# Attention over an image: normalising the next batch's x in half tiles

### What is the reference?

```python
def _gn(v, G=32, eps=1e-5):                       # group norm over 24 channels x 1024 positions
    g = v.reshape(B_, G, C_ // G, H_, W_)
    m = jnp.mean(g, axis=(2, 3, 4), keepdims=True)
    s = jnp.var(g, axis=(2, 3, 4), keepdims=True)
    return ((g - m) / jnp.sqrt(s + eps)).reshape(v.shape)

def attention(x):                                 # 12 heads of 64
    xs = x.reshape(b, c, s).transpose(0, 2, 1)
    q, k, v = jnp.split(xs @ in_proj_w.T + in_proj_b, 3, axis=-1)
    scores = jnp.einsum('bhqd,bhkd->bhqk', q, k) / jnp.sqrt(jnp.float32(64))
    out = jnp.einsum('bhqk,bhkd->bhqd', softmax(scores), v)
    return out @ out_proj_w.T + out_proj_b

y = x + attention(_gn(x))
```

### Which lines change?

The next batch's x is handled in 12 pieces of 128x512, k = 0 to 11: piece k is tile k % 6, the first 512 positions for k below 6 and the second 512 after. The low parts (VectorE) are made in the steps that LOW gives, the high parts one step earlier and the centring two steps earlier, both on ScalarE; the first two pieces are centred in the last step of the pair before. The buffer xs now holds six half tiles, and piece k + 6 is loaded over piece k when the low part of k has been made. The chains wait for the pieces of their own half. The high parts of the first half wait only for the last pair's own q and k chain over the first half, no longer for both. The first batch of all is handled as before.

```diff
--- before.py
+++ after.py
@@ -35,6 +35,11 @@
 
     MAXES = {2: (0,), 3: (1, 2), 4: (3, 4), 5: (5, 6), 6: (7,)}
     OUTS = CT * NH
+
+
+    LOW = {1: (0, 1), 2: (2, 3), 3: (4,), 5: (5,), 6: (6, 7), 7: (8, 9), 8: (10, 11)}
+    HIGH = {g - 1: ks for g, ks in LOW.items()}
+    CENTRE = {g - 2: ks for g, ks in LOW.items()}
     PH = 3
     CONSTS = 16 * (1 + 3 * PAIRS)
     assert S == NH * HALF and NH == 2 and D * 2 == P and CT == 6 and PART == len(STAT_STEPS) and KT * P == S
@@ -187,7 +192,7 @@
         wqk_in = sem("wqk_in")
         w1_in = sem("w1_in")
         w2_in = sem("w2_in")
-        xs_in = [sem(f"xs_in{i}") for i in range(3)]
+        xs_in = [sem(f"xs_in{i}") for i in range(CT)]
         part_in = sem("part_in")
         xr_in = [sem(f"xr_in{i}") for i in range(2)]
         stored = [sem(f"stored{i}") for i in range(2)]
@@ -269,8 +274,16 @@
         def flat(t):
             return t[:].rearrange("p j n -> p (j n)")
 
-        def x_slot(b, j):
-            return xs[:, j % 3, :] if b else work[:, j, :]
+
+        def x_slot(b, k):
+            return xs[:, k % CT // 2, half_of(k % 2)] if b else work[:, k, :]
+
+        def x_place(t, b, k):
+            return t[:, k % CT, half_of(k // CT)] if b else t[:, k, :]
+
+        def x_count(b, k):
+
+            return CT + (b - 1) * OUTS + k + 1 if b else k + 1
 
 
 
@@ -291,8 +304,10 @@
 
         @block.sync
         def _(sp):
-            def load_slot(b, j):
-                sp.dma_start(xs[:, j % 3, :], x_dram[b, :, j, :]).then_inc(xs_in[j % 3], 16)
+            def load_slot(b, k):
+                if k >= CT:
+                    sp.wait_ge(x_lo, x_count(b, k - CT))
+                sp.dma_start(x_slot(b, k), x_dram[b, :, k % CT, half_of(k // CT)]).then_inc(xs_in[k % CT], 16)
 
             def load_raw(u):
                 name, n, h = units[u]
@@ -400,14 +415,13 @@
                         sp.dma_start(spare[j], x_dram[b, :, j, half_of(0)]).then_inc(tail_x_in[0], 16)
 
                 if tail and n + 1 < N:
-                    for j in (3, 4):
-                        sp.wait_ge(x_lo, (b + 1) * CT + j - 2)
-                        load_slot(b + 1, j)
+                    for k in range(CT, CT + 4):
+                        load_slot(b + 1, k)
                 if b and tail:
                     store(0, outs[0])
                 if tail and n + 1 < N:
-                    sp.wait_ge(x_lo, (b + 1) * CT + 3)
-                    load_slot(b + 1, 5)
+                    for k in range(CT + 4, OUTS):
+                        load_slot(b + 1, k)
                 if n + 1 < PAIRS:
                     next_unit(unit_no["qk", n + 1, 0])
 
@@ -443,10 +457,10 @@
                         load_o(b, 1, slice(0, PAIRS - 1), tail_o[1], tail_o_in)
                 if b + 1 < B and pair == PARTS:
                     sp.wait_ge(stats_done, CT + (b + 1) * PARTS)
-                    for j in range(3):
-                        load_slot(b + 1, j)
+                    for k in range(CT):
+                        load_slot(b + 1, k)
                 if b + 1 < B and pair < PARTS:
-                    sp.wait_ge(x_lo, (b + 1) * CT)
+                    sp.wait_ge(x_lo, x_count(b, OUTS - 1) if b else CT)
                     sp.wait_ge(stats_done, CT + b * PARTS + pair)
                     src = x_dram[b + 1].rearrange("p j s -> p (j s)")[:, pair * PART * HALF:(pair + 1) * PART * HALF]
                     sp.dma_start(xs[:].rearrange("p r s -> p (r s)")[:, 0:PART * HALF], src).then_inc(part_in, 16)
@@ -571,19 +585,20 @@
             def centre(b, j):
                 act.wait_ge(mean_read, b + 1)
                 if b:
-                    act.wait_ge(xs_in[j % 3], 16 * (2 * (b - 1) + j // 3 + 1))
+                    act.wait_ge(xs_in[j % CT], 16 * (2 * (b - 1) + j // CT + 1))
                 nc.scalar.activation(x_slot(b, j), x_slot(b, j), ACT.Identity, bias=g_nmean[:]).then_inc(x_cent, 1)
 
             def normalise_hi(b, j):
                 act.wait_ge(gn_rstd, b + 1)
                 if b:
-                    act.wait_ge(x_cent, CT // 2 + (b - 1) * CT + j + 1)
-                    act.wait_ge(chain_done, number["qk", b * PAIRS - 1, 1, 1] + 1)
+
+                    act.wait_ge(x_cent, CT // 2 + (b - 1) * OUTS + j + 1)
+                    act.wait_ge(chain_done, number["qk", b * PAIRS - 1, 1, j // CT] + 1)
                 elif j % 2:
                     act.wait_ge(x_cent_odd, j // 2 + 1)
                 else:
                     act.wait_ge(x_cent, j // 2 + 1)
-                nc.scalar.activation(xh[:, j, :], x_slot(b, j), ACT.Copy, scale=g_rstd[:]).then_inc(x_hi, 1)
+                nc.scalar.activation(x_place(xh, b, j), x_slot(b, j), ACT.Copy, scale=g_rstd[:]).then_inc(x_hi, 1)
 
             def read_chain(c):
                 name, n, h, i = c
@@ -663,10 +678,13 @@
                 if s < TILES and n and g in (5, 7):
                     o_high(n - 1, g // 7, oh[:])
                 if s < TILES and b + 1 < B and pair == PAIRS - 1:
-                    if 1 <= g < 1 + CT:
-                        normalise_hi(b + 1, g - 1)
-                    if g < CT:
-                        centre(b + 1, g)
+                    for k in HIGH.get(g, ()):
+                        normalise_hi(b + 1, k)
+                    for k in CENTRE.get(g, ()):
+                        centre(b + 1, k)
+                if b + 1 < B and pair == PARTS:
+                    for k in CENTRE.get(g - STEPS, ()):
+                        centre(b + 1, k)
                 if s < TILES and unit_of(s + 1) is not None:
                     split_high(unit_of(s + 1))
             for i in range(NH):
@@ -694,8 +712,8 @@
                 nc.vector.tensor_scalar(g_var[:], ps_m[:, HALF:HALF + 1], GN_EPS, None, ALU.add).then_inc(gn_step, 1)
 
             def normalise_lo(b, j):
-                dve.wait_ge(x_hi, b * CT + j + 1)
-                nc.vector.scalar_tensor_tensor(xl[:, j, :], x_slot(b, j), g_rstd[:], xh[:, j, :].bitcast(F32),
+                dve.wait_ge(x_hi, x_count(b, j))
+                nc.vector.scalar_tensor_tensor(x_place(xl, b, j), x_slot(b, j), g_rstd[:], x_place(xh, b, j).bitcast(F32),
                                                ALU.mult, ALU.subtract).then_inc(x_lo, 1)
 
             def read_q(c):
@@ -784,8 +802,9 @@
                     m, at = divmod(s - 1 - i, STEPS)
                     if m >= 0 and m + 1 < N and at == turn_step(m):
                         v_low(m + 1, i)
-                if last and 2 <= g < 2 + CT:
-                    normalise_lo(b + 1, g - 2)
+                if last:
+                    for k in LOW.get(g, ()):
+                        normalise_lo(b + 1, k)
                 if b + 1 < B and pair == PARTS and g == 8:
                     read_mean(b + 1)
                 if b + 1 < B and pair == PARTS and g == 10:
@@ -879,8 +898,8 @@
                         else:
                             pe.wait_ge(w2_in, 32 * (w2_no(("v", n)) + 1))
                     for j in js:
-                        if name == "qk" and h == 0 and i == 0 and n % PAIRS == 0:
-                            pe.wait_ge(x_lo, n // PAIRS * CT + j + 1)
+                        if name == "qk" and h == 0 and n % PAIRS == 0 and (n or not i):
+                            pe.wait_ge(x_lo, x_count(n // PAIRS, i * CT + j))
                         for k, (ww, xx) in enumerate(((w[0], xh), (w[0], xl), (w[1], xh))):
                             last = nc.tensor.matmul(bank[:], ww[:, j, :], xx[:, j, half_of(i)], start=(j == 0 and k == 0),
                                                     stop=(j == CT - 1 and k == 2))
```

### Where does the old version spend its time?

One profiled execution on the slowest core, in us unless ns is written; L12 is line 12 of the kernel. 1 busy time (PEld: TensorE's weight loads), 2 busy tenths in 40 slices (PEclk: granted clock), 3 DMA queues, 4 the chain that ended last, 5 costly groups with the idle time before them and its releaser, 6 DMA issues.

```text
span 3785.6 us, 45148 instructions
## 1 busy us (share of the span) xinstructions
PE 3614.9 (95%) x15968; PEld 2871.5 (76%) x15968; DVE 2803.9 (74%) x2707; ACT 2236.9 (59%) x2422; POOL 2454.9 (65%) x1360
## 2 busy tenths in 40 slices
PE   7888889999999999999999999999999999999998
PEld 5666667777777777777787777877777777777876
DVE  6777777777777777777777777777777777777772
ACT  4655565656665666555656566656565656665652
POOL 2655666766676667666666676667666766676763
PEclk9999999999999999999999999999999999999998
DMA  3322233333332333333332433233333333322343
GB/s 101 96 78 88 84 109 112 108 132 111 118 106 101 129 122 120 103 118 106 121 119 94 140 108 129 98 102 136 113 118 104 106 132 105 126 95 84 120 150 125
DMA packets 184575, 423.25 MB, mean 112 GB/s; under 512 B 21920, under 2 KB 32800, under 8 KB 184352
## 3 DMA queue, kind: packets, MB, share of 16 engines
q1 hardware_dynamic: 184352, 420.37, 32.9%
HBM read 326.18 MB, written 93.72 MB: 111 GB/s over the span
## 4 chain that ended last, share of the span: by engine, by line
PE 75%; DVE 10%; ACT 5%; issue 4%; POOL 3%; DMA 2%; SPq 1%; POOLq 0%; DVEq 0%; ACTq 0%
PE ps_c L885 23%; PE ps_m L915 10%; PE ps_s L994 8%; PE ps_s L996 8%; PE ps_o L945 7%; PE ps_o L948 7%; PE ps_c L903 7%; DVE sums L812 4%; ACT work L650 2%; POOL pl L555 2%; PE ps_m L1025 2%; DVE nmx L736 2%; DMA qb<-max_row 1%; ACT work L661 1%; ACT ph L654 1%
## 5 line engine op out<-in xcount | busy, mean ns | idle before, releaser
L555 POOL TENSOR_TENSOR pl<-work,ph 128x1024 fp32r<-128x1024 f32 x768 | 1873.9, 2440 | 1184.6 <-DVE sums L812 844.2
L650 ACT ACTIVATE work<-ps_s 128x1024 f32<-128x1024 f32 x768 | 785.0, 1022 | 1081.3 <-PE ps_s L996 1077.9
L736 DVE TENSOR_REDUCE nmx<-ps_m 128x1 f32<-128x1024 f32 x764 | 932.4, 1220 | 361.9 <-PE ps_m L915 361.8
L812 DVE TENSOR_TENSOR sums<-sums,work 128x1024 f32<-128x1024 f32 x576 | 890.8, 1547 | 108.0 <-ACT work L650 104.9
L654 ACT ACTIVATE ph<-work 128x1024 fp32r<-128x1024 f32 x768 | 815.2, 1061 | 24.3
L915 PE MATMUL ps_m<-ka,qa 128*128 128x512 f32 x1528 | 504.5, 411 | 97.6 <-POOL qa L517 46.7
L994 PE MATMUL ps_s<-qa,ka 128*128 128x512 f32 x1536 | 515.5, 417 | 33.6 <-DMA qb<-max_row 32.3
L945 PE MATMUL ps_o<-ph,v 128*128 128x512 f32 x1536 | 488.2, 399 | 2.3 <-DVE work L825 2.3
L996 PE MATMUL ps_s<-qb,kb 65*128 65x512 f32 x1536 | 490.1, 401 | 0.0
L948 PE MATMUL ps_o<-pl,v 128*128 128x512 f32 x1536 | 484.9, 397 | 3.4 <-POOL pl L555 3.4
L885 PE MATMUL ps_c<-xh,wqk_h 128*128 128x512 f32 x1152 | 454.3, 394 | 8.8 <-DVE xl L698 7.3
(11 more groups left out here) (144 smaller groups left out, 4598.4 us busy)
## 6 DMA issues: line engine op xcount, KB each, us to landing
w_h<-wo_hi_scratch SPq DMA_DIRECT2D x86, 384.0 KB, 4.3
w_l<-wo_lo_scratch SPq DMA_DIRECT2D x86, 384.0 KB, 5.3
wqk_h<-w_hi_scratch SPq DMA_DIRECT2D x84, 384.0 KB, 4.2
wqk_l<-w_lo_scratch SPq DMA_DIRECT2D x84, 384.0 KB, 4.6
work<-inv_scratch SPq DMA_DIRECT2D x96, 256.0 KB, 3.6
o_scratch<-oh SPq DMA_DIRECT2D x94, 256.0 KB, 2.0
o_scratch<-ol SPq DMA_DIRECT2D x94, 256.0 KB, 2.3
work<-x_dram SPq DMA_DIRECT2D x90, 256.0 KB, 3.0
```

Of the source, the lines that this page charges most:

```text
L555: nc.gpsimd.tensor_tensor(pl[:, s % 2, :], p_f[:, s % 2, :], ph[:, s % PH, :].bitcast(F32), ALU.subtract).then_inc(p_lo, 1)
L650: nc.scalar.activation(p_f[:, s % 2, :], ps_s[:], ACT.Exp, scale=SCALE).then_inc(p_exp, 1)
L736: nc.vector.tensor_reduce(nmx[:, hd % 2, m:m + 1], bank[:], AX_X, ALU.max, negate=True).then_inc(max_done, 1)
L812: nc.vector.tensor_tensor(sums[:], p_f[:, (s - 1) % 2, :] if t == 1 else sums[:], p_f[:, s % 2, :], ALU.add).then_inc(p_sum, 1)
```

### How fast was the old version?

| | us |
|---|---|
| time, median of 3 runs | 3790.53 |
| lowest, highest run | 3787.83, 3792.26 |
| the profiled execution, its own time | 3787.35 |
| span of the profiled execution | 3785.6 |
| TensorE matmul (PE) busy | 3614.9 (95%) |
| weight load (PEld) busy | 2871.5 (76%) |
| VectorE (DVE) busy | 2803.9 (74%) |
| GpSimd (POOL) busy | 2454.9 (65%) |
| ScalarE (ACT) busy | 2236.9 (59%) |

### What happened to the run time?

About level: a run takes 0.23% more time than it did.

| | before | after |
|---|---|---|
| time, median of 17 runs each, us | 3791.67 | 3798.24 |
| lowest, highest run, us | 3785.62, 3794.26 | 3792.82, 3808.16 |
| the profiled execution, its own time, us | 3787.35 | 3807.51 |

The ratio is 1.0023, with a 95% interval from 1.0016 to 1.0029: the change makes the kernel slower by 6 to 11 us (the medians differ by 6.6 us).

What follows compares the result with a forecast made beforehand. Bound by TensorE, except where VectorE falls behind around batch changes. Per change, 3 us from crowded steps plus 1 us at the row of maxima, less 1 us charged: net 3 us by seven, 21 us, giving 3769 us; range 3750 to 3789.

Steps and rivals of the forecast that it cites:

- only one half (about 0.7 us): Steps 3 and 5 keep one half-width low part, step 4 none; steps 1, 2, 6, 7 and 8 get two halves each.
- 1 us a turn back at the row of maxima: A delayed row of maxima behind the three crowded steps should be relieved by 1 us.
- a loss of 1.3 us: Each of the three crowded steps loses about 1.3 us, expected to fall to about 0.3 us.
- The charge for steps 0 to 2: 1 us for 1.4 us of new VectorE work in step 1 and ScalarE's four halves, 2.5 us, in step 0.
- The way to a slower kernel: Step 0's ScalarE halves delay the exponential, steps 1-2 the first maxima, 6-8 the second head: 3804 us; slower 0.10.
- the forecast's 3 us: Gain at each batch change from the three crowded steps losing about 0.3 instead of 1.3 us each.
- 1.5 us a turn for a lower clock: Lower TensorE clock around each batch change costs about 1.5 us of some 7.4 us lost there.

### Why was the prediction wrong?

The forecast was 3769 us, 21 us faster; the kernel takes 3798 us, about 7 us slower.

**The main cause.** The low parts of the next batch's x are now half-width operations, two of them in most steps. Such a pair lets GpSimd in between, and the second half waits until GpSimd's operation ends: in step 6 of a last pair the two halves took 3.55 us (0.74 us each undisturbed). They stand ahead of the last row maximum, so TensorE idled 2.3 us there in every turn of the batch. With the same low parts in the same steps, but each pair in one operation, the kernel took 3783.7 us instead of 3798.2 us, and the pair of step 6 took 1.27 us. With nothing moved and only the low parts of the kernel before split in two, it took 3836.9 instead of 3791.7 us. A low part cut down to one column was still held for 2.44 us, beside a GpSimd operation of 2.40 us.

The Trainium skill states this rule on its page "SBUF — State Buffer", section "Who interferes with whom": VectorE instructions with two SBUF inputs contend with GpSimd instructions that read SBUF, and the order of issue decides who is held, until the other has ended. The traces agree. In step 6 the second half starts 0.45 us behind GpSimd's operation and takes 2.89 us; in the kernel before a whole low part starts 0.22 us ahead of GpSimd's operation, and it is GpSimd's that grows, from 2.4 to 3.30 us. VectorE's half-width operations that read one input from PSUM keep a mean of 0.74 us over all 192 of them.

**The step that failed.** The forecast said that the change gives some steps "only one half (about 0.7 us)" and puts two halves each into steps 1, 2, 6, 7 and 8, and it charged nothing for the pairs of steps 6 to 8; it even expected 1 us a turn back at the row of maxima, on which the second head waits. It took a pair for two times 0.7 us, and the sum of the pieces for that of the whole. What the trace of before had shown was that a whole low part sometimes takes 1.99 or 2.12 us instead of 1.28 us; it wasn't asked what held it. In the kernel after, the low parts cost 108.5 us of VectorE's time instead of 65.6 us; of these 43 us more, splitting without any wait would be 8 us.

**What was right.** The steps with two maxima shrank from 6.16 to 4.97 us; the forecast had 0.3 us left of a loss of 1.3 us, and 0.1 us was left. It wasn't so in every turn: in three of seven a wait of 1.2 us remained in the first of these steps, and in two of the three a single half there took 2.88 us, so one half alone can be held too. Without the low parts of the second half positions the kernel took 3763.1 us, 28 us under before. That run leaves the work out as well, so it bounds what placing them could gain and doesn't show it.

**The charge for steps 0 to 2** was 1 us a turn, for VectorE and ScalarE together. Leaving out all first-half low parts on VectorE brought 5.6 us, 0.8 us a turn; TensorE's wait in step 2 is 1.8 us after and was 1.6 us before. That agrees with the size, and the crowding of these steps on VectorE is not the cause of the loss. No run took ScalarE's four halves in step 0 away.

**The way to a slower kernel** that the forecast named gave 3804 us, near the measured time, but its first part was another mechanism: four halves on ScalarE in step 0 that delay the exponential. With the pairs of low parts merged, those four halves stood in step 0 as well, and the first heads were as short as forecast. Of its parts only the last is shown, that steps 6 to 8 hold back the second head; that the number came near is luck.

**Why the kernel with merged pairs isn't at 3769 us either.** It took 3783.7 us, so the splitting explains 14.5 of the 29 us between forecast and measured time. Its first heads took 41.3 to 42.7 us, where they took 43.3 to 44.0 us before (the first turn, where weights are prepared as well, left out): 2.0 us less a turn, which is the forecast's 3 us less its charge of 1 us. The second heads, which were to gain 1 us, took 39.2 us in five turns and 41.7 us in one, and were 38.8 to 39.3 us: no gain. TensorE comes to step 8 earlier, and its wait for the row of maxima there grows from 1.45 to 2.08 us: in the chain of waits that row's transfer is issued behind GpSimd's low part of the attention output. A part of the gain turned into this wait. The expected gain of 1 us there is the second term that failed.

**The clock.** Behind the idle 2.3 us of step 6 TensorE's granted clock was at the lower of its two levels, 1.2 GHz, for about 3 us in six of the seven turns, and pairs of matmuls took 1.05 us that take 0.63 us otherwise. Over the seven turns of the two profiled executions TensorE was busy 10 us longer for the same matmuls, while its idle time stayed at 57 us. The forecast carried 1.5 us a turn for a lower clock and didn't ask that its number of dips could grow. But the kernel before had such a dip in the second heads of three turns, and these were no longer than those of three others without it (38.8 to 38.9 us against 39.3 us). No run took the clock away alone, so how much of the 7 us would stay without the dips is open.

### What carries over to other kernels?

Before an operation is split, look at what runs beside it on an engine that can hold it: a whole operation may be held once, or hold the other, but each new start is a new chance to be held for all of the other's length. Look for operations of one form whose durations scatter upward (here 1.27 to 2.60 us in the kernel before), and for what ran at that moment; the median of the form is not the price of one more piece. And compare the longest single waits of TensorE as well as their sum: here the sum stayed the same, while the waits became fewer and longer.

### What did the runs show of the hardware?

- A VectorE operation with two SBUF inputs over a single column lasted 2.44 us beside a GpSimd operation of 2.40 us; the shortest of its kind took 0.2 us.
- The holding goes both ways, by who starts first: GpSimd's 2.4 us became 3.30 us behind a whole low part and 2.78 us behind half of one.
- Cutting one VectorE operation of 1.28 us in two, in 42 places of this kernel, made it 45 us slower, about 1.1 us for each cut.
- In the kernel after, the granted clock fell to the lower level behind TensorE gaps of 2.3 us (step 6) in six of seven turns and behind gaps of 2.0 to 2.8 us (step 10) in four of seven; with the low parts behind the maximum, it fell behind the gap of 3.2 us in every turn. In the kernel before it fell behind the step-8 wait of 1.45 us in three of six turns. Which gaps it follows was not settled.
